# The first attention's early layer norms moved into the recurrence's second half, and the row product moved from GpSimd to VectorE

**Profiler page.** One profiled execution on the slowest core, in us unless ns is written; L12 is line 12 of the kernel. 1 busy time (PEld: TensorE's weight loads), 2 busy tenths in 40 slices (PEclk: granted clock), 3 DMA queues, 4 the chain that ended last, 5 costly groups with the idle time before them and its releaser, 6 DMA issues. The chain is left out here.

```text
span 1266.2 us, 24340 instructions
## 1 busy us (share of the span) xinstructions
PE 1049.6 (83%) x9622; PEld 909.4 (72%) x9623; DVE 809.3 (64%) x1492; ACT 672.2 (53%) x1097; POOL 391.0 (31%) x323
## 2 busy tenths in 40 slices
PE   6979998997993896766899788677689979399996
PEld 5667887996992484655699647565579869399996
DVE  6695673648648639985776705997576465545554
ACT  5573642433422556884555255688455456355552
POOL 1000001104004327990111031799012022145553
PEclk9898998998996997998999899799799985599998
DMA  8050002000000000011000000001100039444441
GB/s 287 1 140 1 1 1 104 1 1 1 2 1 1 0 9 27 27 46 39 1 18 18 17 0 13 26 26 44 38 18 18 17 128 359 136 139 136 138 138 45
DMA packets 45658, 68.42 MB, mean 54 GB/s; under 512 B 5793, under 2 KB 37298, under 8 KB 45428
## 3 DMA queue, kind: packets, MB, share of 16 engines
q1 hardware_dynamic: 39224, 45.39, 10.9%
q0 software_dynamic: 4992, 19.54, 5.0%
q10 hardware_dynamic: 1344, 2.11, 0.5%
HBM read 46.02 MB, written 17.73 MB: 50 GB/s over the span
## 5 line engine op out<-in xcount | busy, mean ns | idle before, releaser
L1289 ACT COPY at_area<-at_work 128x512 f32<-128x512 f32 (+1 forms) x120 | 81.4, 721 | 86.8 <-PE at_work L1397 36.3
L1790 ACT ACTIVATE ml_rT<-ml_f,cols 128x512 fp32r<-128x512 f32 x64 | 44.3, 692 | 86.6 <-PE ml_f L47 86.5
L52 DVE TENSOR_TENSOR ml_rT<-ml_r_in,ml_rT 128x512 fp32r<-128x512 f32 x64 | 44.1, 689 | 66.0 <-ACT ml_r_in L1791 65.8
L2400 PE MATMUL moe_up<-moe_hsT,moe_w_up 128*128 128x128 f32 x624 | 77.2, 278 | 0.0
L2400 PEld LDWEIGHTS moe_up<-moe_hsT,moe_w_up 128*128 128x128 f32 x624 | 74.1, 195 | 0.1
L2414 PE MATMUL moe_dn<-moe_w,moe_aT 128*128 x312 | 73.8, 380 | 0.0
L1437 PE MATMUL at_work<-l_k_room,at_area 32*32 32x128 f32 x2048 | 48.7, 298 | 30.1 <-DVE l_t_room L1596 27.8
L45 PE MATMUL ml_f<-ml_w,ml_rT 128*128 128x256 f32 x256 | 72.7, 284 | 0.0
L47 PE MATMUL ml_f<-ml_w,ml_rT 128*128 128x256 f32 x256 | 72.4, 283 | 0.0
L46 PE MATMUL ml_f<-ml_w,ml_rT 128*128 128x256 f32 x256 | 72.4, 283 | 0.0
L1397 PE MATMUL at_work<-w_qk,l_H 128*128 128x512 f32 x128 | 60.9, 631 | 10.9 <-ACT l_H L1285 10.9
(11 more groups left out here) (338 smaller groups left out, 3306.0 us busy)
## 6 DMA issues: line engine op xcount, KB each, us to landing
row_dram<-X SPq DMA_DIRECT2D x16, 512.0 KB, 2.9
moe_w<-in_moe_w SPq DMA_DIRECT2D x16, 512.0 KB, 9.8
l_k_room<-at_area SPq DMA_DIRECT2D x128, 32.0 KB, 1.8
row_dram<-moe_hrow SPq DMA_DIRECT2D x8, 512.0 KB, 7.6
X<-in_x SPq DMA_DIRECT2D x6, 512.0 KB, 9.7
rows<-mod_rows_dram SPq DMA_DIRECT2D x1, 3072.0 KB, 11.4
w_ffn<-in_w_ffn SPq DMA_DIRECT2D x1, 2048.0 KB, 16.0
l_k_room<-in_w SPq DMA_DIRECT2D x2, 1024.0 KB, 5.0
```

What stands on the lines that cost most here:

```text
L1289: return act.copy(out, in_)
L1790: act.activation(rT[:, n % RING, 0, :], f1[:, n % 2, :], ACT.Relu, bias=c.cols[:, col:col + 1])
L2400: last = pe.matmul(up[:, j % 2, m, :], w_up[:, j % 2, k, m * P:(m + 1) * P], hsT[:, j % 2, k, :], start=(k == 0), stop=(k == KD - 1))
```

**Timings so far.**

- median of three runs: 1271.1 us (1270.92 to 1271.41)
- profiled execution, own time: 1268.27 us
- its span: 1266.2 us
- mean granted TensorE clock: 0.914
- TensorE matmuls busy: 1049.6 us (83%)
- VectorE busy: 809.3 us (64%)
- ScalarE busy: 672.2 us (53%)
- GpSimd busy: 391.0 us (31%)

**Computes.**

```python
# layer 0, recurrence (c is carried from batch to batch)
h = _layernorm(x) * (1 + cb) + sb
ft, it = sigmoid(xt @ wf.T + c @ uf.T + bf), sigmoid(xt @ wi.T + c @ ui.T + bi)
gt = tanh(xt @ wc.T + c @ uc.T + bc)
c = ft * c + it * gt
x = x + gb * tanh(xt @ wo.T + c_final @ uo.T + bo)
# layer 1, first attention: two layer norms in a row
h = _layernorm(x, axis=-1) * (1 + ca) + sa
...
skip = x
h = _layernorm(x, ln1_g, ln1_b)
src2 = _diff_attn(h, ...)
```

**Change tried.**

- `next_piece` and `next_root` are the pieces of the early norms, taken out of `mlp` for use by both halves. Of the six pieces of a batch the first is the statistics of X, the second their aggregation, the third and fourth the two passes that form HB, the fifth and sixth the statistics of HB and their aggregation.
- In the recurrence's second half VectorE does the 18 pieces of three batches of half 0, at the places in `IDLE`, and GpSimd the roots, at those in `ROOTS`. HB[0] lies in the room of the recurrence's unsplit weights `w_ffn`.
- The first attention then starts with its second normalization, as the second one did before.
- `look` of the next batch stands behind `update(h, b, 1)`, outside the layer norm.
- The product with the row `gb` is done by VectorE inside `finish`.
- The two sums for lambda are computed in the first half; the rest of lambda stands behind the last `finish`.

```diff
@@ -667,6 +667,54 @@
                         add(b, n)
 
 
+EARLY = 3
+Next = namedtuple("Next", "looked seen eps root part done")
+
+
+def next_piece(c, dve, nx, half, b, piece):
+
+    kind = piece // 4
+    xs = [c.X[:, half * TH + b * TJ + t, :] for t in range(TJ)]
+    hs = [c.HB[half][:, b * TJ + t, :] for t in range(TJ)]
+    if piece in (0, 4):
+        if kind:
+            dve.wait_ge(nx.done, b + 1)
+        if 2 * b + kind:
+            dve.wait_ge(nx.seen, 2 * b + kind)
+        for t in range(TJ):
+            last = dve.bn_stats(c.nx_stats[:, t, :], (hs if kind else xs)[t])
+        last.then_inc(nx.looked, 1)
+    elif piece in (1, 5):
+        dve.wait_ge(nx.looked, 2 * b + kind + 1)
+        for t in range(TJ):
+            last = dve.bn_aggr(c.nx_mv[:, kind, b, t, :], c.nx_stats[:, t, :])
+        last.then_inc(nx.seen, 1)
+    elif piece == 2:
+        dve.wait_ge(nx.seen, 2 * b + 1)
+        for t in range(TJ):
+            last = dve.scalar_tensor_tensor(hs[t], xs[t], c.nx_mv[:, 0, b, t, 0:1], c.rows1[:, b, 1, :],
+                                            ALU.subtract, ALU.mult)
+        last.then_inc(nx.part, 1)
+    else:
+        dve.wait_ge(nx.root, 2 * b + 1)
+        dve.wait_ge(nx.part, b + 1)
+        for t in range(TJ):
+            last = dve.scalar_tensor_tensor(hs[t], hs[t], c.nx_rs[:, 0, b, t:t + 1], c.rows1[:, b, 0, :],
+                                            ALU.mult, ALU.add)
+        last.then_inc(nx.done, 1)
+
+
+def next_root(c, pool, nx, b, kind):
+
+    n = 2 * b + kind
+    pool.wait_ge(nx.seen, n + 1)
+    if n:
+        pool.wait_ge(nx.root, n)
+    pool.tensor_scalar(c.nx_ve[:], c.nx_mv[:, kind, b, :, 1], EPS, None, ALU.add).then_inc(nx.eps, 1)
+    pool.wait_ge(nx.eps, n + 1)
+    pool.tensor_tensor(c.nx_rs[:, kind, b], c.nx_ve[:], c.mhalf[:, 0:TJ], ALU.pow).then_inc(nx.root, 1)
+
+
 def ffn(c):
...
@@ -711,6 +759,12 @@
 
         Y_BANK = (0, 1, 2, 5, 0, 1, 2, 3)
         CU_BANK = (3, 4)
+        nx = Next(*(c.sem("ffn_nx_" + n) for n in Next._fields))
+
+        IDLE = {(0, 0): range(0, 3), (0, 1): range(3, 4), (1, 0): range(4, 7), (1, 1): range(7, 8), (2, 0): range(8, 10),
+                (2, 1): range(10, 13), (3, 0): range(13, 18)}
+
+        ROOTS = {1: ((0, 0),), 2: ((0, 1),), 3: ((1, 0), (1, 1), (2, 0), (2, 1))}
 
         with nc.Block() as block:
 
@@ -740,13 +794,10 @@
                 for h in range(HALVES):
                     for b in range(2 - h, B):
                         rstd(h * B + b)
+                        for n in ROOTS[b] if h == 1 else ():
+                            next_root(c, pool, nx, *n)
                     if h + 1 < HALVES:
                         rstd((h + 1) * B)
-                    for n in range(8):
-                        pool.wait_ge(tanh_ready, h * 8 + n + 1)
-                        pool.tensor_tensor(Y[:, n % 4], Y[:, n % 4],
-                                           c.rows0[:, n // 2, 1:2, :].broadcast_to([P, 2, DM]),
-                                           ALU.mult).then_inc(scaled_ready, 1)
 
             @block.scalar
...
@@ -949,6 +996,9 @@
 
                 def finish(h, n):
                     xs = c.X[:, h * TH + 2 * n:h * TH + 2 * n + 2, :]
+                    dve.wait_ge(tanh_ready, h * 8 + n + 1)
+                    dve.tensor_tensor(Y[:, n % 4], Y[:, n % 4], c.rows0[:, n // 2, 1:2, :].broadcast_to([P, 2, DM]),
+                                      ALU.mult).then_inc(scaled_ready, 1)
                     dve.wait_ge(scaled_ready, h * 8 + n + 1)
                     dve.tensor_tensor(xs, xs, Y[:, n % 4], ALU.add).then_inc(y_free, 1)
 
@@ -961,14 +1011,26 @@
                 dve.tensor_tensor(first_bias[:], gp[:, 5, 0:3 * KD], c.cols[:, COL["bf"]:COL["bf"] + 3 * KD],
                                   ALU.add).then_inc(first_ready, 1)
                 h_split(0, 0)
+                look(1)
                 for h in range(HALVES):
+                    if h == 1:
+                        dve.wait_ge(c.rows1_loaded, 16)
+                        dve.wait_ge(w_low_pool, 2)
                     for b in range(B):
                         if h * B + b + 1 < HALVES * B:
-                            layernorm(h * B + b + 1)
+                            normalize(h * B + b + 1)
                         update(h, b, 0)
                         if b + 1 < B:
                             h_split(h, b + 1)
+                        for p in IDLE.get((b, 0), ()) if h == 1 else ():
+                            next_piece(c, dve, nx, 0, *divmod(p, 6))
                         update(h, b, 1)
+                        if h * B + b + 2 < HALVES * B:
+                            look(h * B + b + 2)
+                        if (h, b) == (0, 1):
+                            lambda_sums(c, dve)
+                        for p in IDLE.get((b, 1), ()) if h == 1 else ():
+                            next_piece(c, dve, nx, 0, *divmod(p, 6))
                     if h == 0:
                         dve.wait_ge(bo_loaded, 16)
                     for r in range(2):
@@ -980,10 +1042,9 @@
                             finish(h, n - 2)
                         if n == 3 and h + 1 < HALVES:
                             h_split(h + 1, 0)
-                    if h + 1 == HALVES:
-                        lambda_on_dve(c, dve)
                     finish(h, 6)
                     finish(h, 7)
+                lambda_on_dve(c, dve)
 
 
 H_, D_, DV = 16, 8, 16
@@ -1000,6 +1061,14 @@
     c.bo1 = c.sb("bo1", [P, DM], ctx=c.layer1)
     c.maskV = c.sb("maskV", [P, G8], ctx=c.layer1)
     c.combine = c.sb("combine", [P, 2, 64], ctx=c.layer1)
+
+    c.w_ffn = c.sb("w_ffn", [P, 8, KD, DM], ctx=c.layer1)
+    c.HB = [c.w_ffn[:].rearrange("p w k n -> p (w k) n")]
+
+    c.nx_stats = c.sb("nx_stats", [P, TJ, 6], ctx=c.layer1)
+    c.nx_mv = c.sb("nx_mv", [P, 2, EARLY, TJ, 2], ctx=c.layer1)
+    c.nx_ve = c.sb("nx_ve", [P, TJ], ctx=c.layer1)
+    c.nx_rs = c.sb("nx_rs", [P, 2, EARLY, TJ], ctx=c.layer1)
     c.at_loaded, c.lam_order, c.lam_exp = c.sem("at_loaded"), c.sem("lam_order"), c.sem("lam_exp")
 
 
...
@@ -1020,22 +1089,22 @@
     act.activation(c.lam[:, 2:4], c.lam[:, 0:2], ACT.Exp).then_inc(c.lam_exp, 1)
 
 
-def lambda_on_dve(c, dve):
+def lambda_sums(c, dve):
     order = Steps(dve, c.lam_order)
     dve.wait_ge(c.at_loaded, 16 * 7)
     order.then(dve.tensor_tensor(c.lam_in[:, 0], c.lam_in[:, 0], c.lam_in[:, 1], ALU.mult))
     order.then(dve.tensor_reduce(c.lam[:, 0:2], c.lam_in[:, 0], AX.X, ALU.add))
+
+
+def lambda_on_dve(c, dve):
+    order = Steps(dve, c.lam_order, 2)
     dve.wait_ge(c.lam_exp, 1)
-
     order.then(dve.scalar_tensor_tensor(c.lam[:, 0:1], c.lam[:, 3:4], LAMBDA_INIT, c.lam[:, 2:3],
                                         ALU.subtract, ALU.subtract))
     dve.tensor_scalar(c.combine[:, 1, :], c.combine[:, 1, :], c.lam[:, 0:1], None, ALU.mult)
 
 
 FF = 1024
-EARLY = 3
-
-
 def feed_forward_room(c):
 
 
...
@@ -1069,7 +1133,7 @@
     nc = c.nc
     c.phase = f"at{h}_"
     AREA, BY_ACT = TH * DM, 4
-    H1, area0 = c.HB[h], c.HB[1 - h][:].rearrange("p t n -> p (t n)")
+    H1, area0 = c.HB[h], c.HB[1 - h].rearrange("p t n -> p (t n)")
     area1 = c.sb("area1", [P, 2 * AREA], ctx=own)
     area2 = c.sb("area2", [P, 2 * AREA], ctx=own)
...
@@ -1154,7 +1218,7 @@
 
     def counted(n):
 
-        return n + 1 if h == 0 else 8 + n - 2 * EARLY + 1
+        return h * (8 - 2 * EARLY) + n - 2 * EARLY + 1
 
     with nc.Block() as block:
...
@@ -1548,7 +1612,7 @@
                 last.then_inc(stats_ready, 1)
 
             def second_norm(b):
-                early = h == 1 and b < EARLY
+                early = b < EARLY
                 means, roots = (c.nx_mv[:, 1, b], c.nx_rs[:, 1, b]) if early else (mv[:, 1], rs[:, 1])
                 if not early:
...
@@ -1559,18 +1623,12 @@
                                              ALU.subtract, ALU.mult)
                 last.then_inc(xhat_ready, 1)
 
-            if h == 0:
-                for b in range(B):
-                    first_norm(b)
-                    second_look(b)
-                    second_norm(b)
-            else:
-                second_norm(0)
-                first_norm(EARLY)
-                second_norm(1)
-                second_look(EARLY)
-                second_norm(2)
-                second_norm(EARLY)
+            second_norm(0)
+            first_norm(EARLY)
+            second_norm(1)
+            second_look(EARLY)
+            second_norm(2)
+            second_norm(EARLY)
 
...
@@ -1997,7 +2015,7 @@
                     if m == 6 and b + 2 < B:
                         normalize(b + 2)
                     if h == 0 and (b, m) in LIGHT:
-                        early(LIGHT.index((b, m)))
+                        next_piece(c, dve, nx, 1, *divmod(LIGHT.index((b, m)), 6))
                     if h == 1:
                         router(b, m)
...
@@ -2504,7 +2522,7 @@
         c.retire(first)
         c.layer0.close()
         c.phase = "l1_"
```

(17 more changed lines are left out.)

**After the run.** New time over old: 0.9898, so faster.

The changed kernel took 1258.73 us (median of 4 runs, 1256.79 to 1259.85), the kernel before 1271.01 us (median of 4, 1269.00 to 1271.41): a ratio of 0.9898, 95% interval 0.9880 to 0.9916, so 12.3 us (1.0%) faster. The profiled execution took 1256.79 us.

The account below looks back on a forecast made before the run. Stages run one after another, so TensorE's idle time at their borders counts: -8.7 at the stages' border, -0.3 between the halves, +0.4 for the last slot, about 0 for the tails: -8.6 us, 1262.5 us, range 1258.5 to 1266.0.

Parts of the forecast that it names:

- 8.7 us at the attention's start: First attention's start: with three batches prepared early, the stage begins with its second normalization, so 407.35 - 398.68 = 8.7 us go.
- TensorE sets the pace in the later batches: First attention's later batches: TensorE's matmuls set the pace there, so the 8.7 us should not be taken back.
- The first half's tail: Recurrence, per half: row product on VectorE 0.7 us, additions cheaper, about +0.25 us for each of eight steps; 0.9 us wait goes.
- a transpose 1.7 us sooner: Border of the halves: with the look and its hand-over out of the chain, the transpose comes some 1.7 us sooner.
- The price of the additions: Recurrence: the addition of X falls from 1.15 us to about 0.7 us once GpSimd no longer works beside it.
- The next batch's statistics and their hand-over out of the chain at the border: Border of the halves: the look of 1.8 us and its 1.47 us hand-over leave the chain.
- What the pieces of the early norms give back in the second half: Second half: first three pieces (3.5 us) in a 2.04 us slot, the fourth delaying the next normalization, return most of the border's gain.
- +0.4 us for the last five pieces: End of the recurrence's second half: the last pieces need about 5.7 us in a slot of 5.28 us, +0.4 us.
- About 0 for the second half's tail: Tails, about 0 in sum: products cost 2 us per half, against 0.9 us of wait and 1.4 us of lambda operations gone.
- "-0.3 between the halves": Border of the halves: transpose 1.7 us sooner, most of it given back by the first four pieces, net -0.3 us.
- The rival: Recurrence: sixteen products exposed on VectorE's chain (11 us), X additions still 1.15 us, giving 1273.5 us; chance of slower 0.03.

**Why the prediction was right about the attention and wrong about the border of the halves.**

The forecast was 1262.5 us, 8.6 us faster, with a range down to 1258.5 us. The kernel took 1258.73 us, against 1271.01 us before in the same runs; the ratio of 0.9898, applied to the 1271.1 us that the forecast started from, gives 1258.1 us. So the gain of 12.3 us (13.0 us by that ratio) lies at the range's lower end or just beyond it. The main cause of the gain is the one that was named: three batches of the first attention's layer norms were computed ahead of it, during the recurrence, and the 8.67 us between VectorE's start in that stage and its second normalization went. A kernel with everything but these early norms shows those 8.67 us again, and took 1265.5 us against 1258.7 us. The forecast fell short at another place, the border between the two halves of the recurrence: the first half's last eight output steps (its tail) and the normalization behind them.

- **8.7 us at the attention's start: right.** The interval from 398.68 to 407.35 us vanished. It was read as a distance on the engine that TensorE waited for, and TensorE's own wait fell by as much (20.7 to 11.9 us). That TensorE sets the pace in the later batches held as well, but for 0.8 us in the first of them (its evictions of the first and second transposes are 12.50 us apart, 11.73 us before), where the granted clock came back later.
- **The first half's tail: wrong in sign, for want of one term.** The step said that the product with the row, now done by VectorE, costs it about 2 us per half, of which the 0.9 us of the first wait for GpSimd come back: 1.1 us longer. (The forecast of a transpose 1.7 us sooner has the tail 1.6 us longer.) From the first addition of the bias to the end of the last addition of X it went from 17.87 us (292.29 to 310.16) to 16.61 us (291.73 to 308.34): 1.26 us shorter. The price of the additions was right: the eight of them averaged 1.17 us before, where the forecast took 1.15 us, and 0.69 us after. What it put at nothing are VectorE's other operations with two SBUF inputs: GpSimd's products held up the two splits of hT between the additions as well, 3.45 us in place of 1.29 us, and these 2.2 us are nearly all of the difference. With an unused product of the same size on GpSimd beside the changed kernel, for which no engine waits, the two tails became 4.9 us and 4.3 us longer and the kernel took 1267.0 us: so it is the running side by side that costs, not the waiting for a result.
- **The next batch's statistics and their hand-over out of the chain at the border: right, and set against a wrong tail.** 3.28 us went (1.80 us for the statistics, 1.47 us for the hand-over to GpSimd and back). With the 1.26 us of the tail the normalization at the border came 4.5 us sooner, where the forecast had 1.7 us. The two moves belong together: with the product alone left on GpSimd, the border was 2.43 us longer than in the changed kernel, 1.10 us of it because the root of the early statistics then stands in GpSimd's queue behind eight products.
- **What the pieces of the early norms give back in the second half: right.** The forecast put it at about 1.4 us (1.7 us sooner at the border, 0.3 us kept). The second half took 1.50 us longer than before, and 1.39 us longer than in the kernel without early norms. That the first four pieces would do it also held.
- **+0.4 us for the last five pieces: wrong, but small.** They filled the slot with no time left over, and the stretch to the first addition of bo was no longer for it (33.54 us against 33.81 us without them).
- **About 0 for the second half's tail: nearly right, but by luck: two errors cancel.** It became 0.41 us shorter, where the forecast's terms give 0.3 us (2 us for the products, less 0.9 us of wait and 1.4 us for the lambda operations moved out of it). With lambda moved but the products left on GpSimd, that tail took 18.99 us, against 19.65 us before and 19.24 us in the changed kernel: moving lambda was worth 0.66 us and not 1.4 us, and moving the product cost 0.25 us and not 1.1 us. The longer lambda operation had itself been held up by GpSimd's product, and took 0.14 us where it now stands:

```profile
394.04 1.23 DVE L1026 TENSOR_TENSOR lam_in<-lam_in 128x16 f32<-128x16 f32 x1
```

- **Not forecast:** 0.4 us more in the first half ahead of its tail (83.45 against 83.02 us). The other kernels of this study have it too (83.39 to 84.01 us); its cause is open.

In the forecast's sum one term failed: "-0.3 between the halves" measured -3.0 us (4.49 us sooner at the border, 1.50 us given back). With it the sum is -11.3 us; from the recurrence's start to the attention's second normalization the two profiled executions differ by 11.64 us. The rival, that sixteen products lie bare on VectorE's chain with the additions still at 1.15 us, named the right condition with the wrong reading: the additions are slow because of GpSimd's product, so both can't be had at once.

**What to carry to other kernels.**

When an elementwise operation runs on GpSimd beside VectorE, price it by everything that VectorE does in that stretch with two SBUF inputs, not by its own row: compare the same operation's duration where GpSimd is idle. In this kernel only the additions stood beside the products in the second tail, and moving the products to VectorE cost 0.25 us; in the first tail two splits stood there too, and moving them gained 1.2 us, or 2.4 us where GpSimd's queue also held a result that VectorE needed next. Preparation for the next stage is worth the whole distance on the engine that the stage's first matmul waits for, less what the pieces push back where their slot is smaller than they are (3.5 us in 2.04 us here); and moving a producer earlier helps in full only if nothing long stands before its second step in another engine's order.

**What the runs showed of the hardware that was not expected.**

**VectorE and GpSimd held each other up by whole instructions.** In these traces an addition with two SBUF inputs that meets a product of GpSimd ends 0.55 us after it, nearly the whole length of its own work (297.37 to 297.97 us, from one to the next), whatever it had waited before: 1.45 us, 1.15 us or, for two splits, 3.45 us. GpSimd's product in turn lasts 1.48 us in place of 1.04 us when VectorE came first. Additions with one input in PSUM stay at 0.68 us throughout.

**TensorE's clock came back at different times in the same code.** After the idle time before the attention the granted clock is at half (1.2 GHz). Stretches of the kernels before, changed, and with the product back on GpSimd (stretch, length, busy times and counts of PE, PEld, VectorE, ScalarE and GpSimd, granted clock, share of DMA, GB/s); the second normalization was at 407.35, 394.67 and 397.94 us:

```profile
413.35:415.35 2.00, 2.00 (x4) 0.82 (x3) 1.97 (x6) 0.00 (x0) 0.00 (x0) 0.50 0.02 4
415.35:417.35 2.00, 2.00 (x6) 0.93 (x5) 0.49 (x6) 1.03 (x1) 1.27 (x2) 0.91 0.00 0
```

```profile
400.67:402.67 2.00, 2.00 (x4) 0.82 (x3) 2.00 (x7) 0.00 (x0) 0.00 (x0) 0.50 0.00 0
402.67:404.67 2.00, 2.00 (x4) 0.86 (x3) 1.62 (x8) 1.04 (x1) 0.23 (x1) 0.52 0.00 0
```

```profile
403.94:405.94 2.00, 2.00 (x4) 0.86 (x3) 2.00 (x7) 0.07 (x1) 0.00 (x0) 0.60 0.00 0
405.94:407.94 2.00, 2.00 (x6) 0.88 (x5) 1.62 (x8) 1.34 (x2) 0.23 (x1) 1.00 0.00 0
```

From 8 to 10 us behind the second normalization it was 0.91 in the kernel before and 0.52 in the changed one; with the product on GpSimd it had been at 1.00 for these 2 us and at 0.60 in the 2 us ahead of them. The work of TensorE is the same in all three, and the shorter idle time of the changed kernel (11.9 against 20.7 us) didn't bring the clock back sooner. From ScalarE's eviction of the first transposes to that of the second it took 11.73 us before, 12.50 us in the changed kernel and 11.34 us with the product on GpSimd. These 0.8 to 1.2 us are a part of what makes whole times of kernels so alike hard to tell apart; what sets the moment is open here. The border of the halves shows the same. With the next batch's statistics put back behind the first tail, TensorE waited 4.7 us for the normalization there (1.4 us in the changed kernel), its granted clock was 0.68 and 0.50 in the two stretches of 2 us behind it (1.00 in both in the changed kernel), and the second half took 68.11 us in place of 67.09 us.
